# Five norms of an audio tower: the inverse root from VectorE's reciprocal and ScalarE's square root

## The chip, the cores and the metric

The kernel runs on all 8 cores of one Trainium2 chip, one program for all, each core with its own slice of the positions and no exchange between cores. The metric is the device time in microseconds of the slowest core.

## What is computed

The reference is an audio tower of depth one. The samples (8 x 120000) go through seven strided convolutions with 128 channels (taps 10, 3, 3, 3, 3, 2, 2), each followed by a layer norm over the channels and an exact GELU. A last norm and a projection to 192 give 374 tokens for each of 8 batches. One attention block over the tokens of a position (12 heads of 16) and one mixture of 8 experts with a shared one follow, each behind a norm and each added to its input.

```python
for w, g, b, s in zip(conv_ws, ln_gs, ln_bs, strides):
    h = _conv1d(h, w, s)
    h = jnp.swapaxes(h, -2, -1)
    h = _fp32_layernorm(h, g, b)
    h = jnp.swapaxes(h, -2, -1)
    h = jax.nn.gelu(h, approximate=False)
...
out = norm_h @ proj_w + proj_b
...
h = h + _L0_attn_ref(_layernorm(h, axis=-1), ...)
h = h + _L0_ffn_ref(_layernorm(h, axis=-1), ...)
```

## The kernel before, in words

Two blocks of engine programs follow each other: `conv_tower` (layers 0 to 5) and `tokens_part` (layer 6, tokens, attention, experts). All engines meet between the two. Matmuls use high and low float16 halves of weights and activations; the weights are centred ahead, so that a norm needs only the variance.

The tower runs in steps of 4096 positions. In a step each unit (half of a group of tiles) goes through the same relay. TensorE convolves into PSUM tile `Y` (L613). VectorE takes `bn_stats` (L872), makes the inverse root of the variance, and multiplies `Y` into `T` (`scale`, L888). TensorE transposes it into a bank `E` (L635), ScalarE applies GELU with gain and bias (L1084), and the result is split into a high and a low half. In the steady steps ScalarE or VectorE makes the high half (L403, L405) and GpSimd the low one (L441). Behind the last full step (`STEPS`) there is a tail of three steps with one unit left in flight at a time. In it VectorE makes both halves straight from the bank: step `STEPS + 1` ends layer 3 (units `(G3, 0)` for layer 3, `(G3, 1)` for what layers 4 and 5 can already do), `STEPS + 2` is layer 4, `STEPS + 3` layer 5.

The inverse root is nine small VectorE instructions, most of them waiting for the one before through a semaphore. In the tower they are `rsqrt_ops` (L789 to L797), on 8 columns; in the token part `rsqrt` (L1747 to L1756), on 4. The first adds the epsilon, the second makes a guess from the bits, the others are two Newton steps. Five norms each stand alone in such a relay: `norm(G3, n + 1)` and `norm(G3, n + 2)` in the tail (layers 4 and 5), and in the token part layer 6, the last norm, and the norm behind the attention's output product. (A sixth, of the tokens ahead of attention, shares its steps with the norms of the values, in `rsqrt_with_values`, L1723 to L1738.)

ScalarE's order in the tail is written by hand: for each unit the halos kept (`keep_halo`, L431, which waits for the convolution), then `split(n)`, then GELU. `split` makes high halves of the expert weights (L1109): seven ahead of unit `(G3, 1)` in step `STEPS + 1`, two (`w3b`, `w2a`) ahead of the same unit in step `STEPS + 2`. GpSimd makes the low halves behind them in the same order (L1211), then those of two small matrices. ScalarE works from a table that holds one set of functions, loaded by its own instruction (ACT_TABLE_LOAD). The program puts small calls on one element ahead of some of them, so that the load comes early: GELU at the start (L1069), Exp ahead of the keys (L1643), Sigmoid behind the last Exp (L1681). Silu's load comes with its first call (L1702).

While TensorE waits in these relays it runs matmuls whose results nobody reads (`keep_busy`, `keep_warm`, L663 and L1378), so many at each place by the table `FILL`.

Of the kernel before, what the change touches and what calls it, by code (L numbers as in the profile page):

```python
# [75 lines left out]
SPLIT_STEPS = {STEPS + 1: [0, 1, 2, 3, 4, 5, 6], STEPS + 2: [7, 8]}  # L76
# [7 lines left out]
FILL = {"projection": 4, "layer 3 norm": 5, "layer 3 gelu": 4, "layer 4 norm": 12, "layer 4 gelu": 9, "layer 5 norm": 11, "layer 5 gelu": 6,  # L84
        "layer 6 norm": 13, "token norm": 9, "layer 6 gelu": 3, "last norm": 12, "experts norm": 6, "experts input": 3}
# [44 lines left out]
def half_tiles(g, s, b):  # L130
    return [n for n, _, _ in tiles_of(g, s) if n // 4 == b]
# [94 lines left out]
def conv_tower(nc, d, keep):  # L226
# [3 lines left out]
    with ctx:  # L230
        def sb(name, shape, dt=f32):
            return ctx.enter_context(nc.sbuf_tensor(name, shape, dt))
# [4 lines left out]
        def sem(name):  # L237
            return ctx.enter_context(nc.semaphore(name))
# [26 lines left out]
        probe = sb("gelu_table_probe", [1, 2])  # L265
# [67 lines left out]
        tail_link = sem("tail_link")  # L333
        row_link = sem("w0_rows_link")
# [465 lines left out]
        def _(dve):  # L800
# [257 lines left out]
            norm(G3, n + 1)  # L1058
            finish(UNIT[G3, 1], n + 1)
            norm(G3, n + 2)  # L1060
            finish(UNIT[G3, 1], n + 2)

        @block.scalar
        def _(act):
# [40 lines left out]
            def split(n):  # L1105

                act.wait_ge(raw_in, 16 * sum(len(list(raw_pieces(w, srcs))) for w, (srcs, _, _) in zip(raw, splits)))
                for k in SPLIT_STEPS.get(n, []):
                    nc.scalar.activation(splits[k][1][:], raw[k][:], ACT.Copy).then_inc(split_high, 1)  # L1109
# [9 lines left out]

            for n in range(STEPS + 1, STEPS + 4):  # L1120
                for u in units_at(n):
                    if UNITS[u] == (G3, 1):
                        if n == STEPS + 1:
                            keep_projection()
                            keep_halo(act, 3, n, G3, half_count(G3, n, 1))
                        keep_halo(act, 4, n, G3, half_count(G3, n, 1))
                        split(n)
                    gelu(u, n)
                    if not vector_high(u, n - BEHIND[u]):
                        high_half(act, u, n)  # L1130
                if n == STEPS + 1:

                    act.wait_ge(qkv_made, 1)
                    nc.scalar.activation(M[:, 0:D], join_q, ACT.Copy).then_inc(qkv_kept, 1)
                    nc.scalar.activation(MH[:, 0:D], join_q, ACT.Copy).then_inc(qkv_high, 1)
                    act.wait_ge(qkv_made, 2)
                    nc.scalar.activation(bias[:, 0:D], join_bias_q, ACT.Copy).then_inc(bias_rounded, 1)
                    act.wait_ge(qkv_made, 3)
                    nc.scalar.activation(bias[:, D:3 * D], join_bias_kv, ACT.Copy).then_inc(bias_rounded, 1)
                    act.wait_ge(qkv_made, 4)  # L1140
                    nc.scalar.activation(M[:, D:3 * D], join_kv, ACT.Copy).then_inc(qkv_kept, 1)
                    nc.scalar.activation(MH[:, D:3 * D], join_kv, ACT.Copy).then_inc(qkv_high, 1)
                    act.wait_ge(join_in, 16 * JOIN_LOADS)
                    nc.scalar.activation(JH[:], wt["proj"][:], ACT.Copy).then_inc(proj_high, 1)
# [4 lines left out]
        def _(pool):  # L1149
# [56 lines left out]

            for n in sorted(SPLIT_STEPS):
                for k in SPLIT_STEPS[n]:
                    _, hi, lo = splits[k]
                    pool.wait_ge(split_high, k + 1)  # L1210
                    nc.gpsimd.tensor_tensor(lo[:], raw[k][:], hi[:], ALU.subtract)  # L1211
# [45 lines left out]
KEPT = (4, 5)  # L1257
MIX_BANKS = (0, 1, 2)
# [17 lines left out]
TOKEN_SIGNALS = ("z_low z_v z_a tiny y6 t6 e6 h6 fl_in fl_t fl_e z pj h0 r2 padded qkv v_s k_s q_s mask vn_f vn vn_h vn_r v_split p_high p_high_a p_low kt kt_s qt qb vt vt_s vv ex "  # L1276
# [3 lines left out]
def tokens_part(nc, keep, wt, out, S, link, out_left):  # L1280
# [3 lines left out]
    with ctx:  # L1284
        def sb(name, shape, dt=f32):
            return ctx.enter_context(nc.sbuf_tensor(name, shape, dt))
# [55 lines left out]
        tiny = sb("table_probe", [1, 2])  # L1342
# [277 lines left out]
        def _(act):  # L1620
            A = nc.scalar.activation

            act.wait_ge(S["e6"], 1)

            A(h6[:].rearrange("c (g b j) -> c b g j", g=GROUPS, b=BATCH),
              B[2][:, 0:NTOK].rearrange("c (b g j) -> c b g j", g=GROUPS, b=BATCH), ACT.Gelu, scale=gain_s[:, 6:7], bias=gains[:, 14:15]).then_inc(S["h6"], 1)
            act.wait_ge(S["fl_e"], 2)
# [14 lines left out]
            act.wait_ge(S["tiny"], 1)  # L1642
            A(tiny[:, 1:2], tiny[:, 0:1], ACT.Exp)  # L1643
# [37 lines left out]
            A(tiny[:, 1:2], tiny[:, 0:1], ACT.Sigmoid)  # L1681
# [5 lines left out]

            for n, some in enumerate((slice(0, 2), slice(2, 3))):
                cols, wide = slice(some.start * TOK, some.stop * TOK), slice(0, (some.stop - some.start) * TOK)
                act.wait_ge(S["yt"], 2 * some.stop)  # L1690
                A(YH[:, cols], B[NORMED_BANKS[n][0]][:, wide], ACT.Copy).then_inc(S["yh"], 1)
                A(YS[0:D2, cols], B[NORMED_BANKS[n][1]][0:D2, wide], ACT.Copy).then_inc(S["yh"], 1)
# [14 lines left out]
        def _(dve):  # L1707
# [33 lines left out]
            def rsqrt(spare, source, n, low=None, eps=None, factor=1.0, dst=None, done=None):  # L1741
                bank, at = spare
                x, xy, a = (B[bank][:, at + k * n:at + (k + 1) * n] for k in range(3))
                y0, xs, y1 = (t[:, 0:n] for t in rt)
                y1 = y1 if dst is None else dst
                if low is not None:
                    chained(v.tensor_scalar(x, source, low, eps, ALU.max, ALU.add))  # L1747
                chained(v.tensor_scalar(y0.bitcast(i32), x.bitcast(i32), -0.5, MAGIC, ALU.mult, ALU.add))

                chained(v.tensor_tensor(xy, x, y0, ALU.mult))  # L1750
                v.scalar_tensor_tensor(a, xy, NEWTON1[0], y0, ALU.mult, ALU.mult)
                chained(v.tensor_tensor(xs, x, y0, ALU.mult))
                v.scalar_tensor_tensor(y0, a, NEWTON1[1], y0, ALU.add, ALU.mult)
                chained(v.scalar_tensor_tensor(xy, a, NEWTON1[1], xs, ALU.add, ALU.mult))
                chained(v.scalar_tensor_tensor(a, xy, NEWTON2[0] * factor, y0, ALU.mult, ALU.mult))
                last = v.scalar_tensor_tensor(y1, a, NEWTON2[1] * factor, y0, ALU.add, ALU.mult)  # L1756
                chained(last) if done is None else last.then_inc(done, 1)
                return y1
# [13 lines left out]
            r = rsqrt((0, NTOK), squares, 4, 0.0, EPS_SUM)  # L1772
# [9 lines left out]
            r = rsqrt((3, NTOK), squares, 4, 0.0, EPS_SUM)  # L1782
# [114 lines left out]
            r = rsqrt((KEPT[1], NTOK), squares, 4, 0.0, D * 1e-5, math.sqrt(D))  # L1897
# [224 lines left out]
```

## Time and profile before

| what | us |
|---|---|
| median of the runs | 262.78 |
| lowest of the runs | 262.06 |
| the profiled execution, device time | 262.55 |
| its span on the slowest core (core 3) | 260.8 |
| spans of the eight cores | 256.6 to 260.8 |

The span runs from the first to the last instruction of one core; the device time holds 1.75 us around it. Times in the rows below are us from the start of core 3's span. The tower ends at 189.4, and the token part takes the other 71 us.

### The profile page before, as it was taken

What the parts mean: (1) busy time and instruction counts of PE and PEld (TensorE: products, weight loads), DVE (VectorE), ACT (ScalarE), POOL (GpSimd) and SP (SyncE); (2) the same over time, 40 slices, a digit from 0 to 9 for tenths busy, and PEclk for the clock granted to TensorE, in tenths of its full rate; (3) what the DMA queues carried; (4) which work ended last, traced back from release to release, by engine and by line L of the source; (5) the groups of instructions that cost most, each with busy time, mean ns of one, the idle gap of its engine ahead of it and who ended that gap; (6) DMA issues with size and microseconds to landing.
All of it is one profiled execution on the core that took longest, in us unless ns stands there. A gap on an engine that the chain in (4) does not pass through costs nothing. (4 is left out here: it accounts for less than half of the span.)

```text
span 260.8 us, 7089 instructions; the slowest of 8 cores (256.6 to 260.8 us)
## 1 busy us (share of the span) xinstructions
PE 239.0 (92%) x2664; PEld 183.9 (71%) x2664; DVE 208.8 (80%) x722; ACT 157.3 (60%) x297; POOL 140.9 (54%) x164
## 2 busy tenths in 40 slices
PE   6999998999899999999998989899998996969994
PEld 2465967996898989899978987555354674836673
DVE  2586889999898998899875998966568968877975
ACT  2108689299668949877895763657112697625440
POOL 1513579659948857886886754293770050003351
PEclk9555899999999999999999999999999999599999
DMA  5601131014013103001700000000000000000001
GB/s 107 172 13 34 33 113 36 21 47 122 5 39 101 49 21 112 2 3 40 209 3 4 4 3 0 3 1 0 0 3 0 3 1 1 4 3 0 0 3 47
DMA packets 7555, 8.87 MB, mean 34 GB/s; under 512 B 1909, under 2 KB 6208, under 8 KB 7520
## 3 DMA queue, kind: packets, MB, share of 16 engines
q1 hardware_dynamic: 7326, 8.25, 11.2%
q8 instruction: 21, 0.34, 0.5%
q10 hardware_dynamic: 194, 0.16, 0.4%
q14 instruction: 14, 0.11, 0.1%
HBM read 6.76 MB, written 0.29 MB: 27 GB/s over the span
## 5 line engine op out<-in xcount | busy, mean ns | idle before, releaser
L441 POOL TENSOR_TENSOR act<-gelu,act 128x512 f16<-128x512 f32 (+2 forms) x91 | 94.9, 1050 | 46.3 <-ACT act L405 35.4
L613 PE MATMUL Y<-conv_w_high,act 128*128 128x128 f16 x1104 | 105.4, 221 | 4.1 <-POOL act L441 3.6
L613 PE MATMUL Y<-conv_w_low,act 128*128 128x128 f16 x552 | 97.3, 221 | 0.0
L613 PEld LDWEIGHTS Y<-conv_w_high,act 128*128 128x128 f16 x1104 | 88.5, 99 | 8.3 <-POOL act L441 5.7
L1084 ACT ACTIVATE gelu<-E,ident_and_gains,gain_scaled 128x512 f32<-128x512 f32 (+2 forms) x91 | 68.4, 759 | 41.8 <-PE E L657 22.0
L613 PEld LDWEIGHTS Y<-conv_w_low,act 128*128 128x128 f16 x552 | 54.6, 99 | 4.5 <-issue 0.9
L405 ACT ACTIVATE act<-gelu 128x512 f16<-128x512 f32 (+2 forms) x81 | 48.9, 610 | 0.8 <-POOL act L433 0.5
L872 DVE BATCH_NORM_STATS2 stats<-Y 128x6 f32<-128x256 f32 x96 | 36.4, 419 | 6.8 <-PE Y L613 6.5
L888 DVE TENSOR_TENSOR scaled<-Y,rsqrt_g 128x512 f32<-128x512 f32 (+3 forms) x49 | 30.6, 658 | 0.8
L635 PE MATMUL E<-ident_and_gains,scaled 128*128 128x128 f32 x186 | 28.7, 276 | 2.7 <-DVE scaled L888 2.3
L1993 POOL TENSOR_TENSOR hidden_low<-hidden,hidden_high 128x384 f16<-128x384 f32 x9 | 8.4, 931 | 35.4 <-ACT hidden_high L1704 35.4
L635 PEld LDWEIGHTS E<-ident_and_gains,scaled 128*128 128x128 f32 x186 | 20.5, 141 | 7.2 <-DVE scaled L888 4.7
L657 PE MATMUL E<-windows_stacked,w_stacked 120*128 120x512 f16 x44 | 17.2, 392 | 0.7 <-ACT gelu L1084 0.7
L663 PE MATMUL Y<-conv_w_high 128*128 128x512 f16 (+1 forms) x64 | 14.7, 369 | 0.0
L1084 ACT ACTIVATE E<-E,ident_and_gains,gain_scaled 128x512 f32<-128x512 f32 (+2 forms) x9 | 5.1, 596 | 11.8 <-PE E L635 11.8
L1378 PE MATMUL bank<-conv_w_high 128*128 128x512 f16 x46 | 11.1, 384 | 0.0
L1704 ACT ACTIVATE hidden_high<-hidden 128x384 f16<-128x384 f32 x9 | 4.7, 523 | 9.6 <-DVE hidden L1908 9.6
L663 PEld LDWEIGHTS Y<-conv_w_high 128*128 128x128 f16 x64 | 6.1, 99 | 5.7 <-issue 0.5
L1983 POOL TENSOR_TENSOR values_and_one<-values_as_they_come,attn_scale 128x576 f32<-128x576 f32 x1 | 1.1, 1146 | 14.9 <-DVE values_normed_halves L1831 14.9
L530 PE MATMUL Y<-idle_work 128*128 128x512 f16 x17 | 7.6, 579 | 1.2 <-DVE idle_work L809 1.2
L1917 DVE SCALAR_TENSOR_TENSOR resid<-bank,cw,resid 128x192 f32<-128x192 f32 x24 | 8.4, 411 | 0.2
L1841 DVE TENSOR_TENSOR weights_turned_low<-bank,weights_turned_high 128x336 f16<-128x336 f32 x12 | 5.9, 505 | 2.6 <-ACT bank L1671 2.6
(420 smaller groups left out, 441.7 us busy)
## 6 DMA issues: line engine op xcount, KB each, us to landing
windows_stacked<-windows_high_low SPq DMA_DIRECT2D x33, 40.0 KB
raw<-in_w SPq DMA_DIRECT2D x6, 192.0 KB, 2.8
raw<-in_w SPq DMA_DIRECT2D x12, 96.0 KB, 2.7
windows<-in_x SPq DMA_DIRECT2D x22, 40.0 KB
raw<-in_w SPq DMA_DIRECT2D x3, 288.0 KB, 3.5
conv_w<-in_wconv SPq DMA_DIRECT2D x1, 640.0 KB, 6.0
conv_w<-in_wconv SPq DMA_DIRECT2D x2, 192.0 KB, 3.9
w_qkv<-in_wqkv SPq DMA_DIRECT2D x1, 288.0 KB
```

Of the source, the lines that this page charges most:

```text
L405: ins = nc.scalar.activation(dst, src, ACT.Copy)
L441: ins = ops.tensor_tensor(act_cols(layer, 1, col, cols, s), gelu_place(u, n)[:, c:c + cols], act_cols(layer, 0, col, cols, s), ALU.subtract)
L613: last = nc.tensor.matmul(Y[YPAIR[g]][:, n, :], src[:, part, c:c + 255:2], wt_part[:, w + tap, :], start=(k == 0), stop=(k == 3 * taps - 1))
L635: last = nc.tensor.transpose(E[bank_of(u, n)][:, t * 128:t * 128 + 128], T[YPAIR[g]][:, place, :], ident[:])
L657: nc.tensor.matmul(E[bank_of(u, n)][:], W0P[:, c % 4, :], S[:, c // 4, :], start=True, stop=True)\
L663: nc.tensor.matmul(dst, WH[:, 0, :], WH[:, 0:tiles, :].rearrange("p t c -> p (t c)"), start=True, stop=True)
L872: made = nc.vector.bn_stats(stats[:, p, :], pair)
L888: nc.vector.tensor_tensor(T[YPAIR[g]][:, p, :], Y[YPAIR[g]][:, p, :], group_root[g][5][:, p].unsqueeze(2).to_broadcast([128, len(places), ...
L1084: ins = nc.scalar.activation(gelu_place(u, n)[:, c:c + cols], E[bank_of(u, n)][:, c:c + cols], ACT.Gelu, scale=gain_s[:, layer:layer + 1], ...
L1378: nc.tensor.matmul(B[7][:], WH[:, 0, :], WH[:, 0:COLS // CH, :].rearrange("p t c -> p (t c)"), start=True, stop=True)
L1917: ins = v.scalar_tensor_tensor(h0[:, g, :], pair(out_banks(n), g), cw[:, g, e:e + 1], h0[:, g, :], ALU.mult, ALU.add)
L1993: nc.gpsimd.tensor_tensor(UL[:, n, :], U[n % 2][:], UH[:, n, :], ALU.subtract).then_inc(S["hid_low"], 1)
```

## The change

The inverse root of five norms becomes three instructions on two engines. VectorE adds the epsilon and takes the reciprocal, ScalarE takes the square root of that (with a factor of 192 inside the root for the output norm), and VectorE waits for it and scales. ScalarE gets small calls of Sqrt, Gelu and Sigmoid on one element around each, so the table is changed ahead of each root and changed back behind it (the square root of the last norm is followed, as before, by the early call of Exp). The high halves of `w3b` and `w2a` move from step `STEPS + 2` to step `STEPS + 1`, ahead of the GELU of unit `(G3, 0)`. Four entries of `FILL` fall by three each. The sixth norm, the ones of the steady steps and layer 3's stay as they are.

```diff
-SPLIT_STEPS = {STEPS + 1: [0, 1, 2, 3, 4, 5, 6], STEPS + 2: [7, 8]}
+SPLIT_UNITS = {(G3, 1): [0, 1, 2, 3, 4, 5, 6], (G3, 0): [7, 8]}
...
-FILL = {"projection": 4, "layer 3 norm": 5, "layer 3 gelu": 4, "layer 4 norm": 12, "layer 4 gelu": 9, "layer 5 norm": 11, "layer 5 gelu": 6,
-        "layer 6 norm": 13, "token norm": 9, "layer 6 gelu": 3, "last norm": 12, "experts norm": 6, "experts input": 3}
+FILL = {"projection": 4, "layer 3 norm": 5, "layer 3 gelu": 4, "layer 4 norm": 9, "layer 4 gelu": 9, "layer 5 norm": 8, "layer 5 gelu": 6,
+        "layer 6 norm": 10, "token norm": 9, "layer 6 gelu": 3, "last norm": 9, "experts norm": 6, "experts input": 3}
...
-            norm(G3, n + 1)
-            finish(UNIT[G3, 1], n + 1)
-            norm(G3, n + 2)
-            finish(UNIT[G3, 1], n + 2)
+            for k in (1, 2):
+                dve.wait_ge(y_ready[G3], half_count(G3, n + k, 1))
+                statistics(G3, n + k, half_tiles(G3, n + k, 1), link[G3], norm_links[G3])
+                x, over = group_root[G3][0:2]
+                norm_links[G3][0] += 1
+                nc.vector.tensor_scalar(x, every_square, 0.0, EPS_SUM, ALU.max, ALU.add).then_inc(link[G3], 1)
+                dve.wait_ge(link[G3], norm_links[G3][0])
+                nc.vector.reciprocal(over, x).then_inc(tail_over, 1)
+                dve.wait_ge(tail_root, k)
+                scale(G3, n + k, 1)
+                finish(UNIT[G3, 1], n + k)
...
+            def root(n):
+
+                k = n - STEPS - 1
+                nc.scalar.activation(probe[:, 2 * k:2 * k + 1], probe[:, 0:1], ACT.Sqrt)
+                act.wait_ge(tail_over, k)
+                nc.scalar.activation(group_root[G3][5], group_root[G3][1], ACT.Sqrt).then_inc(tail_root, 1)
+                nc.scalar.activation(probe[:, 2 * k + 1:2 * k + 2], probe[:, 0:1], ACT.Gelu)
+
             for n in range(STEPS + 1, STEPS + 4):
                 for u in units_at(n):
                     if UNITS[u] == (G3, 1):
...
                         keep_halo(act, 4, n, G3, half_count(G3, n, 1))
-                        split(n)
+                    if n == STEPS + 1 and UNITS[u] in SPLIT_UNITS:
+                        split(UNITS[u])
+                    if n > STEPS + 1:
+                        root(n)
                     gelu(u, n)
...
+            inverse = [B[bank][:, NTOK + 4:NTOK + 8] for bank in ROOT_BANKS]
+
+            def root(n, factor=1.0):
+
+                act.wait_ge(S["over"], n)
+                A(rt[2][:], inverse[n - 1], ACT.Sqrt, scale=factor).then_inc(S["root"], 1)
+
+            act.wait_ge(S["tiny"], 1)
+            A(tiny[:, 2:3], tiny[:, 0:1], ACT.Sqrt)
+            root(1)
+            A(tiny[:, 3:4], tiny[:, 0:1], ACT.Gelu)
             act.wait_ge(S["e6"], 1)
...
+            A(tiny[:, 4:5], tiny[:, 0:1], ACT.Sqrt)
+            root(2)
             act.wait_ge(S["fl_e"], 2)
...
-            A(tiny[:, 1:2], tiny[:, 0:1], ACT.Sigmoid)
+            A(tiny[:, 6:7], tiny[:, 0:1], ACT.Sqrt)
...
+            root(3, float(D))
+            A(tiny[:, 7:8], tiny[:, 0:1], ACT.Sigmoid)
...
+            def one_over_root(source, eps):
+
+                bank = B[ROOT_BANKS[roots_taken[0]]]
+                chained(v.tensor_scalar(bank[:, NTOK:NTOK + 4], source, 0.0, eps, ALU.max, ALU.add))
+                v.reciprocal(bank[:, NTOK + 4:NTOK + 8], bank[:, NTOK:NTOK + 4]).then_inc(S["over"], 1)
+                roots_taken[0] += 1
+                dve.wait_ge(S["root"], roots_taken[0])
+                return rt[2]
...
-            r = rsqrt((0, NTOK), squares, 4, 0.0, EPS_SUM)
+            r = one_over_root(squares, EPS_SUM)
...
-            r = rsqrt((3, NTOK), squares, 4, 0.0, EPS_SUM)
+            r = one_over_root(squares, EPS_SUM)
...
-            r = rsqrt((KEPT[1], NTOK), squares, 4, 0.0, D * 1e-5, math.sqrt(D))
+            r = one_over_root(squares, D * 1e-5)
```

## Rows read from the trace of the kernel before

**Rows 1.** The page: the chain that ended last, by engine.

```profile
PE 10%; DVE 10%; ACT 5%; issue 1%; DVEq 0%
```

**Rows 2.** The chain in order of time, 189 to 236 us (start, us, what).

```profile
189.42 1.18 PE bank L1392 x18
...
191.42 0.18 DVE bank L1747
...
192.96 0.57 DVE normed_tokens L1773
...
194.16 0.68 ACT h L1625
...
196.33 0.18 DVE bank L1747
...
229.69 0.18 DVE bank L1747
...
231.23 0.49 DVE xn L1899
...
232.62 0.39 ACT y_high L1691
```

**Rows 3.** Timeline, VectorE (start, us, engine, line, operation, out<-in, count, [idle before]).

```profile
179.45 0.17 DVE L789 TENSOR_SCALAR Y<-stats 128x8 f32<-128x8 f32 x1
...
181.03 0.56 DVE L888 TENSOR_TENSOR scaled<-Y,rsqrt_g 128x384 f32<-128x384 f32 x1
...
185.56 0.17 DVE L789 TENSOR_SCALAR Y<-stats 128x8 f32<-128x8 f32 x1
...
187.15 0.29 DVE L888 TENSOR_TENSOR scaled<-Y,rsqrt_g 128x128 f32<-128x128 f32 x1
```

**Rows 4.** Timeline, ScalarE, layer 3 to the gate.

```profile
174.76 0.75 ACT L1084 ACTIVATE E<-E,ident_and_gains,gain_scaled 128x512 f32<-128x512 f32 x1 [2.99 <-PE E L635]
...
178.65 0.21 ACT L431 ACTIVATE act<-act 128x2 f16<-128x2 f16 x1 [1.05 <-PE Y L613]
178.76 1.15 ACT L1109 ACTIVATE w_w3b_high<-raw 128x1152 f16<-128x1152 f32 x1
179.81 1.63 ACT L1109 ACTIVATE w_w2a_high<-raw 128x1728 f16<-128x1728 f32 x1
182.22 0.89 ACT L1084 ACTIVATE E<-E,ident_and_gains,gain_scaled 128x256 f32<-128x256 f32 x2 [0.78 <-PE E L635]
187.92 0.43 ACT L1084 ACTIVATE E<-E,ident_and_gains,gain_scaled 128x128 f32<-128x128 f32 x1 [4.81 <-PE E L635]
...
201.72 0.71 ACT L1641 ACTIVATE values_as_they_come<-bank 128x384 f32<-128x384 f32 x2
202.45 1.28 ACT L1643 ACT_TABLE_LOAD   x1
203.74 0.20 ACT L1643 ACTIVATE table_probe<-table_probe 1x1 f32<-1x1 f32 x1
...
235.17 0.19 ACT L1697 ACTIVATE sc<-bank 128x24 f32<-128x24 f32 x1 [0.99 <-PE bank L1573]
```

**Rows 5.** Groups of instructions of VectorE: its reciprocals (busy us, mean ns).

```profile
L1861 DVE RECIPROCAL one_over_sum<-bank 128x12 f32<-128x12 f32 x3 | 0.7, 228 | 0.3 <-PE bank L1514 0.3
...
L1954 DVE RECIPROCAL wsum<-wsum 128x3 f32<-128x3 f32 x1 | 0.2, 176 | 0.0
```

**Rows 6.** Timeline, GpSimd, its last instruction ahead of the token part.

```profile
186.97 0.55 POOL L1217 TENSOR_TENSOR proj_low<-w_proj,proj_high 128x192 f16<-128x192 f32 x1
```

**Rows 7.** Timeline, TensorE, the fills of the layer 4 norm.

```profile
178.45 2.75 PE L663 MATMUL Y<-conv_w_high 128*128 128x512 f16 x12
```

**Rows 8.** Busy us of each engine by stretch; PEclk is the granted clock.

```profile
178.40:189.40 11.00, 9.79 (x52) 4.29 (x50) 6.55 (x29) 4.11 (x6) 7.56 (x5) 1.00 0.00 0
...
216.00:222.00 6.00, 3.60 (x35) 2.18 (x32) 5.24 (x13) 4.96 (x15) 0.00 (x0) 1.00 0.01 3
222.00:224.00 2.00, 1.98 (x75) 2.00 (x76) 1.93 (x6) 1.98 (x4) 0.00 (x0) 0.59 0.03 8
```

More of the change, by code:

```diff
@@ L264, in conv_tower @@
         H.append(H5)
-        probe = sb("gelu_table_probe", [1, 2])
+        probe = sb("gelu_table_probe", [1, 6])
         p_mean = sb("proj_mean", [128, 1])
@@ L333, in conv_tower @@
         tail_link = sem("tail_link")
+        tail_over = sem("tail_over_done")
+        tail_root = sem("tail_root_done")
         row_link = sem("w0_rows_link")
@@ L1103, in _, with split @@
             high_half(act, 15, STEPS)
-            def split(n):
+            def split(kind):
                 act.wait_ge(raw_in, 16 * sum(len(list(raw_pieces(w, srcs))) for w, (srcs, _, _) in zip(raw, splits)))
-                for k in SPLIT_STEPS.get(n, []):
+                for k in SPLIT_UNITS[kind]:
                     nc.scalar.activation(splits[k][1][:], raw[k][:], ACT.Copy).then_inc(split_high, 1)
@@ L1205, in _ @@
                 step(n)
-            for n in sorted(SPLIT_STEPS):
-                for k in SPLIT_STEPS[n]:
+            for kind in SPLIT_UNITS:
+                for k in SPLIT_UNITS[kind]:
                     _, hi, lo = splits[k]
@@ L1257 @@
 KEPT = (4, 5)
+ROOT_BANKS = (0, 3, KEPT[1])
 MIX_BANKS = (0, 1, 2)
@@ L1272, in out_banks @@
     return (1, 3) if n == NFE - 1 else ((4, 5), (6, 7))[n % 2]
-TOKEN_SIGNALS = ("z_low z_v z_a tiny y6 t6 e6 h6 fl_in fl_t fl_e z pj h0 r2 padded qkv v_s k_s q_s mask vn_f vn vn_h vn_r v_split p_high p_high_a p_low kt kt_s qt qb vt vt_s vv ex "
+TOKEN_SIGNALS = ("z_low z_v z_a tiny over root y6 t6 e6 h6 fl_in fl_t fl_e z pj h0 r2 padded qkv v_s k_s q_s mask vn_f vn vn_h vn_r v_split p_high p_high_a p_low kt kt_s qt qb vt vt_s vv ex "
                  "s0 s0in ex0 p0t p0_high p0_low av o ot ot_s ot_l op xn yt yh yl gate sig f1 f3 silu gated hid_high hid_low fo acc square v_raw vt_v").split()
@@ L1341, in tokens_part @@
         UL = sb("hidden_low", [128, NFE, NTOK], f16)
-        tiny = sb("table_probe", [1, 2])
+        tiny = sb("table_probe", [1, 8])
         block = ctx.enter_context(nc.Block())
@@ L1641, in _ @@
                 A(raw[:, some, :], values(bank, some), ACT.Copy).then_inc(S["v_raw"], 1)
-            act.wait_ge(S["tiny"], 1)
-            A(tiny[:, 1:2], tiny[:, 0:1], ACT.Exp)
+            A(tiny[:, 5:6], tiny[:, 0:1], ACT.Exp)
             act.wait_ge(S["r2"], 1)
@@ L1739, in rsqrt_with_values @@
                 return u1
[L1741 to L1758, printed above, removed]
+            roots_taken = [0]
+            def one_over_root(source, eps):
[5 more added lines that the diff above has]
+                return rt[2]
             halves = stats[:].rearrange("p a (t x) -> p (a t) x", x=3)
```

## The prediction

> **What bounds the kernel now.** I read the page's chain first, then the chain in order of time, then the timelines of VectorE and ScalarE. The chain that ended last spends 10% each on TensorE and VectorE and 5% on ScalarE [rows 1]. That is little more than a quarter of the span, because it can only be followed back to 189.42, where the two blocks meet [rows 2]. Behind that point no engine is full. The reader should see a relay: VectorE's nine small instructions from 191.42 to 192.96, TensorE's transposes, ScalarE's GELU at 194.16, and the next norm at 196.33 [rows 2]. Hand-offs between engines are short: the scaling ends at 193.53 and, by the chain, TensorE follows in 0.04. The tail of the tower, 178 to 189, has the same shape [rows 3, 4] although the chain does not reach it. One unit is in flight, each engine waits for the one before, and ScalarE's two GELUs at 182.22 and 187.92 were both released by TensorE's transposes. So whatever shortens a link of these five relays moves the end, unless ScalarE has something else to do at that moment. That is the question here, because the change gives ScalarE twelve table loads where it had four.
>
> **The inverse root itself.** Before: from the epsilon step to the scaling 179.45 to 181.03 = 1.58 and 185.56 to 187.15 = 1.59 in the tail [rows 3], 191.42 to 192.96 = 1.54 and 229.69 to 231.23 = 1.54 in the token part [rows 2]. The last norm has the same instructions as the latter; I take 1.54. After: the epsilon step stays (0.17 and 0.03 to the next, 0.20). A reciprocal takes 176 ns on 3 columns and 228 ns on 12 [rows 5]; for 4 columns I take 0.18 and for 8 columns 0.20. No row shows Sqrt. The nearest is ScalarE's smallest call from a bank, 128x24 in 0.19 [rows 4], and the far end is its call on 128x128 with gains, 0.43 [rows 4]. I take 0.19, as 4 and 8 columns are nearer to 24. Two hand-offs of 0.04 and 0.03. Sum 0.66 in the tail and 0.64 in the token part. If ScalarE is free, a norm gains 0.92 or 0.90. With 0.43 for the root it is 0.24 less each.
>
> **The table loads.** A load takes 1.28. It began at 202.45, 0.02 behind the end of the call before (201.72 + 0.71), and its first use began at 203.74, 0.01 behind its own end [rows 4]. A small call is 0.20 long and lets the next start after 0.11, as the halo at 178.65 did for the call at 178.76 [rows 4]. So a switch costs 1.30 until the first small call and 1.41 until real work. Now each place, in before's times:
>
> - Layer 4. The halo ends at 178.86, the load runs to 180.16, the root could start at 180.27. Its input is there at 179.45 + 0.20 + 0.20 + 0.04 = 179.89, so ScalarE is late by 0.38. The root ends at 180.46 and scaling starts at 180.49 instead of 181.03: 0.54 gained. The load of Gelu then runs to 181.77 and GELU can start at 181.88. Its data would be there at 182.22 - 0.54 = 181.68. GELU gains 0.34, not 0.92.
> - Layer 5. ScalarE's two GELUs of layer 4 end at 183.11; the load of Sqrt and the small call are over by 184.6, long before the input at 185.97. The root ends at 186.19, the load of Gelu at 187.49, GELU at 187.60. Its data would be there at 187.00. GELU gains 0.32.
> - Layer 6. The load starts with the block at about 189.5 and is done by 191.1; the input is there at 191.42 + 0.20 + 0.18 + 0.04 = 191.84. The root ends at 192.03, Gelu is loaded at 193.33, and GELU starts at 193.44. Its data would be there at 194.16 - 0.90 = 193.26. Gain 0.72.
> - Last norm. GELU ends at 194.84, Sqrt is ready by 196.3, its input comes at 196.75. Gain 0.90. The calls behind it up to the keys need no new table if the small set also has Identity, Square and Copy, as Gelu's and Exp's had here. Exp's load stays where it was, under VectorE's work.
> - Output norm. Sqrt is loaded behind the last Exp, where Sigmoid was. The root ends at 230.30, Sigmoid's load at 231.60, and the copy of `y` can start at 231.71, as its data comes at 232.62 - 0.90 = 231.72. Gain 0.90.
>
> Sum 0.34 + 0.32 + 0.72 + 0.90 + 0.90 = 3.18. So in the three places with a GELU behind the norm it is no longer VectorE's link that ends last but the load back to Gelu, by 0.20, 0.60 and 0.18.
>
> On this the Trainium skill speaks against the change: ScalarE: Activation LUTs, section What ACT_TABLE_LOAD costs, puts a switch at 1283 ns plus about 1380 ns of drain, some 2.66 us. The trace has the same load, and no drain behind or ahead of it. By the page's figure the sum would be a loss of 4.9 in place of the gain.
>
> **The two high halves.** In before, `w3b` and `w2a` hold ScalarE from 178.76 to 181.44 [rows 4], which cost nothing, as its GELU came at 182.22. Left there, they would put the load of Sqrt behind 181.44 and the root at 182.85, 2.6 later than forecast, and layer 4 would lose 2.2 instead of gaining 0.34. Moved, they run in ScalarE's idle time of 2.99 ahead of the GELU at 174.76, which begins at 171.77 [rows 4]. They need 1.05 + 1.63 = 2.68 and end at 174.45. So they fit with 0.3 to spare, and cost nothing. No DMA moves. GpSimd's low halves follow earlier by about 4; its last instruction ahead of the token part ends at 187.52 [rows 6], ahead of the layer 5 GELU's end at 188.35 [rows 4], so it was not what the blocks waited for, and now is less so.
>
> **The fills.** Each is about 0.21 (a 128x512 matmul at full clock; twelve take 2.75 with the last one's length [rows 7]), three less is 0.64 in a wait that gets shorter by 0.54 to 0.90. In layer 4 eight tenths of the room is still filled. In layer 5 eight fills end within 0.1 of the transposes' new start, and that is covered by the load of Gelu. I cost them at nothing. What they could change is the granted clock. It stood at 1.00 through 178.4 to 189.4 with TensorE busy 9.79 of 11.0, and fell (0.59 in the 2 us behind 222) after a stretch in which it was busy 3.60 of 6 [rows 8]. With six fills less in a stretch 0.66 shorter, TensorE would be busy 8.5 of 10.3, far nearer to the first than to the second. I expect no new fall.
>
> **Sum.** The profiled execution had 262.55; 262.55 - 3.18 = 259.37. The median of the runs shown is 262.78, 0.23 above it, so the forecast is 259.6. The span should be 257.6. A change of 2% (5.3) is about what a measurement of this kernel can tell from none.
>
> **Rivals.**
>
> 1. The root's turn through ScalarE costs more than the nearest rows. With 0.43 for the root at all five places and a load that starts a little later, 5 x 0.24 = 1.2 and 0.3 go: 261.1. For it: no row shows Sqrt. Against: hand-offs and small calls are uniform in this trace. A missing Copy or Square in Sqrt's table would belong here too, one load of 1.3 that mostly lies in idle time of ScalarE.
> 2. A switch costs two loads' length, not one, 2.57 (the drain, or a load that waits for something). Point from which it decides: as soon as the switch back to Gelu takes over 1.6 to 2.1, the norm loses. Layer 4: load to 181.43, root to 181.73, Gelu to 184.32, GELU 184.43, +2.21. Layer 5: root to 186.19, GELU 188.87, +0.95. Layer 6: Sqrt only ready at 192.2, root to 192.4, GELU 195.1, +0.9. Last norm: Sqrt ready at 197.5, root to 197.7, -0.12. Output: 232.98 for 232.62, +0.36. Sum +4.3: 267.1. Against it stand the rows at 202.45 and 203.74. The page named above would make it 267.7.
> 3. The granted clock falls in the tail, since fills were taken out and ScalarE's lateness opens gaps. Layer 6's 18 matmuls of 1.18 [rows 2] double, and three sets of transposes (0.63, 0.48 and 0.63 between VectorE's scaling and ScalarE's start) lose up to 0.45 each: +2.5, so 262.1. Against: the busy shares above.
> 4. All five norms gain in full, as the load back is covered after all (the data of GELU comes later than I place it, or a load is started sooner): 5 x 0.91 = 4.55, 258.2. Against: 1.28 is longer than the 1.2 and 0.8 between root and GELU in layers 4 and 5.
>
> **Chances.** Forecast 0.66 (its own range 258.8 to 260.6), rival 1 0.13, rival 2 0.05, rival 3 0.09, rival 4 0.07. The range 258.2 to 262.3 holds the forecast, the first rival and most of the third; it leaves out rival 2 and half of rival 4. Faster by over 2% (under 257.5) 0.03, within 2% 0.94, slower (over 268.0) 0.03: most of rival 2 lies within.
>
> **What would show it.** Right: VectorE's epsilon step to scaling 0.64 to 0.66 in four of the norms and near 1.04 in layer 4; twelve rows of ACT_TABLE_LOAD of 1.28 in place of four; the GELUs of layers 4, 5 and 6 starting right behind a small call, not released by TensorE; `w3b` and `w2a` between 171.7 and 174.5, and the GELU behind them still near 174.76; the clock 1.00 to the stretch near 219. Wrong: a gap behind a load, a thirteenth load, at Identity, Square or Copy, the GELU near 174.8 late, or the granted clock below 1 between 178 and 205.

## The result, and the profile after

The changed kernel takes 259.25 us (median of four runs, 258.86 to 259.35) against 262.65 for the kernel before beside it. One of the four runs of the kernel before was in a slower state of the chip (285.87) and is left out of the ratio; the other three have a median of 262.53. The ratio is 0.9874, 95% interval 0.9855 to 0.9893, so 3.3 us less, and within 2%. The profiled execution took 259.22 (before 262.55); its span on the slowest core, now core 0, is 257.4 (before 260.8). The page gives the span and the chain by engine; the shares have hardly moved [rows 1]:

```profile
span 257.4 us, 7050 instructions; the slowest of 8 cores (253.9 to 257.4 us)
...
DVE 9%; PE 9%; ACT 5%; issue 1%; DVEq 0%
```

The timeline of ScalarE (start, us, engine, line, operation, tiles, [idle before and releaser]) from layer 3 to the GELU of layer 5, answers to [rows 4]:

```profile
171.96 1.18 ACT L1118 ACTIVATE w_w3b_high<-raw 128x1152 f16<-128x1152 f32 x1
173.01 1.66 ACT L1118 ACTIVATE w_w2a_high<-raw 128x1728 f16<-128x1728 f32 x1
175.04 0.75 ACT L1093 ACTIVATE E<-E,ident_and_gains,gain_scaled 128x512 f32<-128x512 f32 x1 [0.37 <-PE E L637]
...
178.93 0.21 ACT L433 ACTIVATE act<-act 128x2 f16<-128x2 f16 x1 [1.05 <-PE Y L615]
179.16 1.28 ACT L1132 ACT_TABLE_LOAD   x1
180.45 0.20 ACT L1132 ACTIVATE gelu_table_probe<-gelu_table_probe 1x1 f32<-1x1 f32 x1
180.56 0.15 ACT L1134 ACTIVATE rsqrt_g<-Y 128x8 f32<-128x8 f32 x1
180.73 1.28 ACT L1135 ACT_TABLE_LOAD   x1
182.03 0.20 ACT L1135 ACTIVATE gelu_table_probe<-gelu_table_probe 1x1 f32<-1x1 f32 x1
182.13 0.85 ACT L1093 ACTIVATE E<-E,ident_and_gains,gain_scaled 128x256 f32<-128x256 f32 x2
...
185.89 0.18 ACT L1134 ACTIVATE rsqrt_g<-Y 128x8 f32<-128x8 f32 x1 [1.40 <-DVE Y L1067]
186.09 1.28 ACT L1135 ACT_TABLE_LOAD   x1
187.38 0.20 ACT L1135 ACTIVATE gelu_table_probe<-gelu_table_probe 1x1 f32<-1x1 f32 x1
187.49 0.40 ACT L1093 ACTIVATE E<-E,ident_and_gains,gain_scaled 128x128 f32<-128x128 f32 x1
```

The reader should see two things. The root of layer 4 has no idle time before it: its input, a reciprocal that ended at 180.16, had waited for the load. The GELUs at 182.13 and 187.49 start with no idle time behind a small call, where before both were released by TensorE. The loads are now the last link, as forecast. Nothing is hidden around a load of 1.28: it begins 0.02 behind the end of the call before (180.71 to 180.73), and the small call begins 0.01 to 0.02 behind its end.

VectorE's timeline, layer 4 and layer 6 to the last norm, answers to [rows 3] and to the chain of [rows 2]:

```profile
179.73 0.17 DVE L1065 TENSOR_SCALAR Y<-stats 128x8 f32<-128x8 f32 x1
179.94 0.22 DVE L1067 RECIPROCAL Y<-Y 128x8 f32<-128x8 f32 x1
180.75 0.56 DVE L890 TENSOR_TENSOR scaled<-Y,rsqrt_g 128x384 f32<-128x384 f32 x1 [0.59 <-ACT rsqrt_g L1134]
...
190.87 0.17 DVE L1781 TENSOR_SCALAR bank<-tstats 128x4 f32<-128x4 f32 x1
191.07 0.19 DVE L1782 RECIPROCAL bank<-bank 128x4 f32<-128x4 f32 x1
191.50 0.56 DVE L1800 TENSOR_TENSOR normed_tokens<-bank,t_rsqrt 128x384 f32<-128x384 f32 x1 [0.24 <-ACT t_rsqrt L1649]
191.98 1.74 DVE L1803 CAST ident_f<-ident_and_gains 128x128 f16<-128x128 f32 x1
...
194.38 0.43 DVE L1792 BATCH_NORM_STATS2 tstats<-bank 128x6 f32<-128x256 f32 x1
```

From the epsilon step to the scaling it is 1.02 in layer 4 and 0.63 in layer 6 (179.73 to 180.75, 190.87 to 191.50). The cast of 1.74 is new, and the prediction had nothing of it.

To see where the time went I took the same marks from the timelines of all eight cores and the median over the cores. They agree within 0.02 except where a spread stands:

| stretch | before | after | difference | forecast |
|---|---|---|---|---|
| GELU of layer 3 to the halo of layer 4 | 3.89 | 3.89 | 0 | 0 |
| halo to GELU of layer 4 | 3.57 | 3.20 | -0.37 | -0.34 |
| to GELU of layer 5 | 5.70 | 5.36 | -0.34 | -0.32 |
| to VectorE's first clear of the token part | 1.53 | 1.41 | -0.12 | 0 |
| to the statistics of layer 6 | 1.17 | 1.17 | 0 | 0 |
| to GELU of layer 6 | 3.54 | 2.82 | -0.72 | -0.72 |
| to the statistics of the last norm | 1.38 | 1.49 | +0.11 | 0 |
| to `z_high` on ScalarE | 3.49 | 2.58 | -0.91 | -0.90 |
| to the output norm's epsilon step | 30.68 (30.27 to 30.69) | 30.41 (30.34 to 30.70) | | 0 |
| to the copy of `y` | 2.93 | 2.03 | -0.90 | -0.90 |
| to the end | 28.11 (28.09 to 28.18) | 28.03 (27.98 to 28.10) | -0.08 | 0 |

Without the attention stretch, the sum from the GELU of layer 3 to the copy of `y` goes from 27.19 to 23.96 in the median of the cores: 3.23 less, where 3.18 were forecast. The attention stretch is 30.2 to 31.2 in all kernels of this study and on each kernel's own cores, and the GELU of layer 3 begins at 171 to 175 from core to core. These two decide which core is the slowest and by how much, so each stage is read from all cores, and an edit of 0.3 us is seen in the table before it is seen in the time. The last 0.08 have no cause that I found.

### The profile page after: what moved, and what is told of

It is laid out like the page before. It is cut to its first block and busy times, and to the rows that moved or that the text cites. A ratio compares the mean times of both kernels' runs of the same rounds, so it can differ in the third digit from the quotient of the medians.

```text
span 257.4 us, 7050 instructions; the slowest of 8 cores (253.9 to 257.4 us)
## 1 busy us (share of the span) xinstructions
PE 235.8 (92%) x2652; PEld 182.5 (71%) x2652; DVE 205.0 (80%) x687; ACT 169.6 (66%) x318; POOL 141.0 (55%) x164
## 5 line engine op out<-in xcount | busy, mean ns | idle before, releaser
L665 PE MATMUL Y<-conv_w_high 128*128 128x512 f16 (+1 forms) x58 | 13.3, 368 | 0.0
L1399 PE MATMUL bank<-conv_w_high 128*128 128x512 f16 x40 | 9.6, 379 | 0.0
L665 PEld LDWEIGHTS Y<-conv_w_high 128*128 128x128 f16 x58 | 5.4, 98 | 5.0 <-issue 0.5
L405 DVE CAST act<-E 128x512 f16<-128x512 f32 (+2 forms) x9 | 4.3, 495 | 4.3 <-ACT E L1093 4.3
```

What stands on the lines that cost most here:

```text
L665: nc.tensor.matmul(dst, WH[:, 0, :], WH[:, 0:tiles, :].rearrange("p t c -> p (t c)"), start=True, stop=True)
L1399: nc.tensor.matmul(B[7][:], WH[:, 0, :], WH[:, 0:COLS // CH, :].rearrange("p t c -> p (t c)"), start=True, stop=True)
```

## The experiments

My theory was that each norm is as short as the later of two chains allows, VectorE's root or ScalarE's two loads, and that a switch costs its load and nothing else. The rivals that the result left open: a hidden extra per switch that the shorter root pays for, the fills, the moved weights, and the cast of 1.74 as the cause of the last norm's +0.11. All ratios are to the kernel before.

**1. The roots without a change of table.** Four roots and the small calls before them take Copy in place of Sqrt (the output norm keeps its root). This kernel leaves the square root out of the four norms.

```diff
-nc.scalar.activation(group_root[G3][5], group_root[G3][1], ACT.Sqrt).then_inc(tail_root, 1)
+nc.scalar.activation(group_root[G3][5], group_root[G3][1], ACT.Copy).then_inc(tail_root, 1)
...
-            A(tiny[:, 2:3], tiny[:, 0:1], ACT.Sqrt)
+            A(tiny[:, 2:3], tiny[:, 0:1], ACT.Copy)
```

> Leaves out the square root of four norms (layers 4, 5, 6 and the last): ScalarE copies the reciprocal, at the same places and sizes, so no table is changed there; the output norm is as in the changed kernel. Theory (the way back to Gelu's table is the last link in layers 4, 5 and 6, hand-offs are cheap): the GELU of layer 4 starts 0.55 sooner behind the halo, that of layer 5 0.58 sooner behind it, that of layer 6 0.18 sooner, and they are released by TensorE again. But the 0.18 of layer 6 is lost again, since VectorE's cast of the identity ends only with GpSimd's two mask instructions: together 1.1, 258.1 us. Rival (the switches are hidden or cheap, and the turn through ScalarE costs the time): under 0.3 sooner, 259.0 us. Rival on the cast (slow by itself): 1.3, 257.9 us.

Measured: 258.09, ratio 0.9834 (0.9811 to 0.9856). ScalarE's timeline, layer 4, core 7:

```profile
178.80 0.21 ACT L433 ACTIVATE act<-act 128x2 f16<-128x2 f16 x1 [1.06 <-PE Y L615]
178.91 0.19 ACT L1132 ACTIVATE gelu_table_probe<-gelu_table_probe 1x1 f32<-1x1 f32 x1
180.05 0.18 ACT L1134 ACTIVATE rsqrt_g<-Y 128x8 f32<-128x8 f32 x1 [0.95 <-DVE Y L1067]
180.12 0.19 ACT L1135 ACTIVATE gelu_table_probe<-gelu_table_probe 1x1 f32<-1x1 f32 x1
181.46 0.89 ACT L1093 ACTIVATE E<-E,ident_and_gains,gain_scaled 128x256 f32<-128x256 f32 x2 [1.15 <-PE E L637]
```

The loads around the root are gone, and the GELU again waits for TensorE. Halo to GELU is 2.66 (0.54 less than after), GELU to GELU in the next layer 4.72 (0.64 less), statistics to GELU in layer 6 2.63 (0.19 less): the loads cost 0.54, 0.64 and 0.19 where 0.58, 0.60 and 0.18 were worked out. But only 1.00 of these 1.37 reached the stages' sum. The blocks met 0.18 later behind the GELU of layer 5, and the last norm's statistics came 0.20 later behind the GELU of layer 6. So two more limits lie right behind the loads; experiments 2 to 4 are on these.

**2. GpSimd's masks later.** GpSimd makes the attention's two masks only once the flattened `h` is there, so that nothing of its work lies beside the cast.

```diff
             pool.wait_ge(S["tiny"], 1)
+            pool.wait_ge(S["fl_in"], 1)
```

> GpSimd's two mask instructions wait for the transposes of the last norm (later by some 3 us, nobody needs them before 203). Theory (VectorE's cast of the identity, 1.74 us in the changed kernel, waits until they end): the cast takes 0.2 to 0.25, the statistics of the last norm follow the GELU by 1.37 as before and not 1.49, 0.1 us in all, 259.1 us. Rival (the cast is slow for another reason): it stays at 0.8 or more, and the time stays 259.25.

Measured: 258.77, ratio 0.986 (0.9837 to 0.9883). The cast of the identity on VectorE, and GpSimd's two masks, come from the timelines of core 3 (before), core 0 (changed) and core 5 (this kernel). Before, the cast and then the masks:

```profile
193.43 0.84 DVE L1776 CAST ident_f<-ident_and_gains 128x128 f16<-128x128 f32 x1
```

```profile
191.95 2.24 POOL L1973 TENSOR_TENSOR values_normed_halves<-w_near_v,no_bias 128x576 f16<-128x576 f32 x2
```

The masks in the changed kernel, whose cast is shown above (191.98, 1.74 long):

```profile
191.39 2.24 POOL L2000 TENSOR_TENSOR values_normed_halves<-w_near_v,no_bias 128x576 f16<-128x576 f32 x2
```

This kernel, the cast and then the second mask:

```profile
191.39 0.22 DVE L1803 CAST ident_f<-ident_and_gains 128x128 f16<-128x128 f32 x1
...
193.66 0.43 DVE L1792 BATCH_NORM_STATS2 tstats<-bank 128x6 f32<-128x256 f32 x1 [1.42 <-PE bank L1424]
```

```profile
193.70 2.25 POOL L2001 TENSOR_TENSOR values_normed_halves<-w_near_v,no_bias 128x576 f16<-128x576 f32 x2 [2.87 <-PE bank L1424]
```

The same cast takes 0.22 with GpSimd idle, and the statistics then wait for TensorE. Beside the masks it takes whatever is left of them: before, it ended at 194.27 and the masks at 194.19; after, at 193.72 and 193.63. Both times it ends 0.08 to 0.09 behind them, though it starts earlier in the changed kernel. From VectorE's first clear to the cast it is 3.98 before and 3.08 after, while the masks start 2.50 and 2.49 behind that clear: so 0.90 less in VectorE's part turned 0.84 into 1.74. GELU to statistics is 1.35, 0.14 less than after. The cause of the +0.11 is shown.

**3. The casts first.** The three casts go ahead of the wait for layer 6's matmuls, into VectorE's idle time, but there beside GpSimd's clears.

```diff
+            chained(v.tensor_copy(ident16[:], ident[:]))
+            chained(v.tensor_copy(near_l[:], wt["near_l"][:]))
+            chained(v.tensor_copy(near_r[:], wt["near_r"][:]))
             dve.wait_ge(S["y6"], 1)
...
-            chained(v.tensor_copy(ident16[:], ident[:]))
-            chained(v.tensor_copy(near_l[:], wt["near_l"][:]))
-            chained(v.tensor_copy(near_r[:], wt["near_r"][:]))
```

> VectorE's three casts (identity and two mask factors) stand ahead of its wait for layer 6, where it idles for 1 us. If GpSimd's clears, which only write, leave the cast alone: the casts take about 0.8 together inside the idle time, and the kernel is at 259.1 us. If the cast waits for them too: it ends at block start + 2.5, the statistics of layer 6 start 2.1 us late, 261.3 us.

Measured: 262.05, ratio 0.9983 (0.9965 to 1.0001). VectorE, then GpSimd, core 6:

```profile
189.31 0.96 DVE L1797 CAST ident_f<-ident_and_gains 128x128 f16<-128x128 f32 x1
...
190.31 0.58 DVE L1798 CAST same_position_left<-w_near_l 17x128 bf16<-17x128 f32 x1
190.93 1.24 DVE L1799 CAST same_position_right<-w_near_r 17x384 bf16<-17x384 f32 x1
192.20 0.43 DVE L1792 BATCH_NORM_STATS2 tstats<-bank 128x6 f32<-128x256 f32 x1
```

```profile
189.13 1.06 POOL L1993 MEMSET keys<- 128x1152 f32 x1 [5.02 <-POOLq L230]
190.13 0.69 POOL L1994 MEMSET values_and_one<- 128x612 f32 x1
190.76 1.13 POOL L1995 MEMSET queries<- 16x1152 f32 x1
```

Each cast is held by a clear that reads nothing: they end at 190.27, 190.89 and 192.17, the clears at 190.19, 190.82 and 191.89. The statistics of layer 6 come 1.82 later on seven cores (2.1 expected). On core 4 they come 4.32 later, because the first cast is held through all three clears and both masks, VectorE and then GpSimd:

```profile
186.04 4.71 DVE L1797 CAST ident_f<-ident_and_gains 128x128 f16<-128x128 f32 x1
```

```profile
188.43 2.24 POOL L1999 TENSOR_TENSOR values_normed_halves<-w_near_v,no_bias 128x576 f16<-128x576 f32 x2
```

It ends at 190.75, the masks at 190.67. The rest of the loss has another cause. TensorE stood idle for 1.74 (4.24 on core 4) ahead of layer 6's transposes. On three cores the granted clock stayed at 1.00, and there the sum of the stages is 25.57, 1.61 more than in the changed kernel. On the other five it fell (0.93, 0.50 and 0.72 in the 2 us stretches from 194 to 200 on core 6), nine fills took 3.34 to 3.77, and the sum is 26.68 to 26.81, and 29.96 on core 4.

**4. The fills of before.** The four counts in `FILL` back to 12, 11, 13 and 12.

```diff
-FILL = {"projection": 4, "layer 3 norm": 5, "layer 3 gelu": 4, "layer 4 norm": 9, "layer 4 gelu": 9, "layer 5 norm": 8, "layer 5 gelu": 6,
-        "layer 6 norm": 10, "token norm": 9, "layer 6 gelu": 3, "last norm": 9, "experts norm": 6, "experts input": 3}
+FILL = {"projection": 4, "layer 3 norm": 5, "layer 3 gelu": 4, "layer 4 norm": 12, "layer 4 gelu": 9, "layer 5 norm": 11, "layer 5 gelu": 6,
+        "layer 6 norm": 13, "token norm": 9, "layer 6 gelu": 3, "last norm": 12, "experts norm": 6, "experts input": 3}
```

> The changed kernel with the four fill counts of before (12, 11, 13, 12). Theory: in layers 4 and 5 the three more fills run beside ScalarE's load and cost nothing; in layer 6 they end 0.35 behind the scaling, in the last norm 0.4 behind it: together 0.6, 259.9 us, and the granted clock is 1.00 from 178 to 205 with either count. Rival (the fills cost nothing, as TensorE takes them in the wait): 259.25. Rival (fewer fills cost clock in the changed kernel): below 259.2.

Measured: 259.41, ratio 0.9882 (0.9862 to 0.9901), not to be told from the changed kernel by its time. The stages show it: the blocks meet 0.14 later (1.55 for 1.41), layer 6 takes 0.31 more and the last norm 0.15 more, while the wait for the casts gives 0.11 back: 0.49 in sum. TensorE, layer 6, core 4:

```profile
189.67 2.97 PE L1399 MATMUL bank<-conv_w_high 128*128 128x512 f16 x13
192.48 0.49 PE L1404 MATMUL bank<-ident_and_gains,normed_tokens 128*128 128x128 f32 x3
```

Thirteen fills end behind the scaling and the transposes queue behind them. The granted clock is 1.00 with either count; the fills taken out did not lower it. So the cut of the fills is worth 0.49 and belongs to the change.

**5. The two high halves left in place.** `w3b` and `w2a` again ahead of layer 4's unit, as before, now ahead of its root.

```diff
-SPLIT_UNITS = {(G3, 1): [0, 1, 2, 3, 4, 5, 6], (G3, 0): [7, 8]}
+SPLIT_UNITS = {STEPS + 1: [0, 1, 2, 3, 4, 5, 6], STEPS + 2: [7, 8]}
...
-                    if n == STEPS + 1 and UNITS[u] in SPLIT_UNITS:
-                        split(UNITS[u])
+                    if UNITS[u] == (G3, 1) and n in SPLIT_UNITS:
+                        split(n)
                     if n > STEPS + 1:
                         root(n)
```

> The changed kernel with the two high halves (w3b, w2a) back behind the halo of layer 4. Theory: they hold ScalarE for 2.68, the load of Sqrt starts that much later, and the GELU of layer 4 starts 2.6 later, the rest as in the changed kernel: 261.8 us. Rival (GpSimd's low halves then end late too and hold the meeting of the blocks): GpSimd would end at 187.5 against 188.5, so nothing more. Rival (they cost nothing as before): 259.25.

Measured: 262.5, ratio 0.998 (0.9963 to 0.9998). Halo to GELU of layer 4 is 5.79, 2.59 more, as the prediction had it (2.6); on three cores it is 5.94. The blocks meet 1.41 behind the GELU of layer 5, as in the changed kernel, so GpSimd's later low halves hold nothing. In seven of eight cores more is lost, through the clock. TensorE and the busy windows of core 5 (columns: stretch, length, busy us of PE, PEld, DVE, ACT, POOL, granted clock, DMA share, GB/s):

```profile
181.66 0.55 PE L637 MATMUL E<-ident_and_gains,scaled 128*128 128x128 f32 x3 [3.10 <-DVE scaled L890]
182.05 3.53 PE L665 MATMUL Y<-conv_w_high 128*128 128x512 f16 x9
```

```profile
182.00:184.00 2.00, 2.00 (x8) 0.79 (x7) 0.65 (x3) 1.97 (x5) 2.00 (x2) 0.64 0.00 0
184.00:186.00 2.00, 2.00 (x11) 1.09 (x9) 0.59 (x2) 0.79 (x2) 1.52 (x2) 0.51 0.00 0
```

Nine fills, 2.10 at full clock in the changed kernel, take 3.53 behind an idle time of 3.10. The clock was at 0.51, the lower of its two levels (1.2 GHz), and the matmuls of layer 5 stand in line behind them. GELU of layer 4 to GELU of layer 5 is 5.91 to 6.28 in those cores for 5.36.

**6. The move alone.** The kernel before with `w3b` and `w2a` one layer sooner, its Newton roots kept.

```diff
-                        split(n)
+                    if n == STEPS + 1 and UNITS[u] in SPLIT_UNITS:
+                        split(UNITS[u])
```

> The kernel before with nothing but the two high halves moved to ahead of the GELU of layer 3. Theory: they fit in ScalarE's idle time there (0.3 to spare) and held nobody where they stood: ratio 1.000, 262.7 us, the layer 4 GELU 3.57 behind its halo as before. Rival (GpSimd's end was what the blocks waited for): up to 0.3 faster. Rival (they run into the GELU): slower by 0.3.

Measured: 262.91, ratio 1.0001 (0.9984 to 1.0019). The sum of the stages is 27.20, as before. The move alone gives nothing; with experiment 5, it is the condition for the root in layer 4.

**7. Layer 4's load ahead of the halo.** Sqrt is loaded before ScalarE waits for the halo, not behind it.

```diff
-                nc.scalar.activation(probe[:, 2 * k:2 * k + 1], probe[:, 0:1], ACT.Sqrt)
                 act.wait_ge(tail_over, k)
...
+                        if n > STEPS + 1:
+                            k = n - STEPS - 1
+                            nc.scalar.activation(probe[:, 2 * k:2 * k + 1], probe[:, 0:1], ACT.Sqrt)
                         keep_halo(act, 4, n, G3, half_count(G3, n, 1))
```

> The changed kernel with the small call of Sqrt ahead of layer 4's halo instead of behind it, so the load starts about 1 us sooner in ScalarE's idle time. Theory: the root of layer 4 starts as soon as the reciprocal is there (epsilon step to scaling 0.67, not 1.02), and the GELU 0.35 sooner: 258.9 us. Rival (the load is not what holds the root): no change, 259.25.

Measured: 259.33, ratio 0.9863 (0.9839 to 0.9888). Core 2:

```profile
178.32 1.28 ACT L1144 ACT_TABLE_LOAD   x1
...
179.72 0.20 ACT L433 ACTIVATE act<-act 128x2 f16<-128x2 f16 x1
180.61 0.18 ACT L1133 ACTIVATE rsqrt_g<-Y 128x8 f32<-128x8 f32 x1 [0.70 <-DVE Y L1067]
```

The root now waits for its input (0.70 idle) and not for the load. The halo is 0.37 later and halo to GELU 0.71 shorter, so the layer gains 0.34. That is below what the time can tell.

**8. One switch more.** A small call of Exp between the root of layer 5 and the small call of Gelu.

```diff
+                if k == 2:
+                    nc.scalar.activation(probe[:, 1:2], probe[:, 0:1], ACT.Exp)
                 nc.scalar.activation(probe[:, 2 * k + 1:2 * k + 2], probe[:, 0:1], ACT.Gelu)
```

> The changed kernel with one more small call, of Exp, between the root of layer 5 and the small call of Gelu. Theory: a switch is 1.28 + 0.02 and a small call 0.11: the GELU of layer 5 starts 1.4 us later and the whole kernel ends 1.4 later, 260.65 us. Rival (a switch costs more, as with a drain of its own): 2.7 later, 261.9. Rival (the GELU is held by its data): under 0.8 later.

Measured: 260.56, ratio 0.9915 (0.9884 to 0.9945). GELU of layer 4 to GELU of layer 5 is 6.86 for 5.36, on all cores: one load and one small call, 1.50 (1.4 expected), and no second 1.3. Three cores lose more behind it. TensorE and windows of core 7:

```profile
187.99 0.22 PE L1415 MATMUL bank<-conv_w_high,act 128*128 128x128 f16 x1 [2.30 <-PEq L230]
...
188.99 4.01 PE L1401 MATMUL bank<-conv_w_high 128*128 128x512 f16 x10
192.84 0.38 PE L1406 MATMUL bank<-ident_and_gains,normed_tokens 128*128 128x128 f32 x2
```

```profile
188.00:190.00 2.00, 2.00 (x21) 1.40 (x22) 0.90 (x5) 1.44 (x2) 2.00 (x3) 0.79 0.03 8
190.00:192.00 2.00, 2.00 (x6) 0.76 (x5) 1.73 (x4) 1.55 (x3) 2.00 (x3) 0.50 0.00 0
```

An idle time of 2.30, the clock at 0.50, ten fills in 4.01, and the transposes behind them: statistics to GELU of layer 6 is 4.18 for 2.82. On the five cores where the clock stayed at 1.00 it is 2.82.

**9. Masks later and the early load together,** the edits of 2 and 7.

> The changed kernel with both: the mask instructions later, and layer 4's load of Sqrt ahead of the halo. The two act on different links (0.14 in the last norm, 0.34 in layer 4), so they should add up: 0.48 less in the stages from layer 3's GELU to the copy of y, and 0.5 less time than the changed kernel on the same chip. Rival (one eats the other, as the cast did with layer 6's gain): 0.35 or less.

**10. The changed kernel once more,** beside it on the same chip.

> The changed kernel itself, on the chip of the other two: ratio 0.987 as before, 259.3 us. It is the mark that the others are held against.

Measured: 258.73, ratio 0.9855 (0.9834 to 0.9876), and 258.98, ratio 0.9846 (0.9823 to 0.987). The stages' sum is 23.46 and 23.96: the two edits add up to 0.50. The medians differ by 0.25 one way and the ratios by 0.0009 the other, both within the intervals. The changed kernel itself has 0.9846 here and 0.9874 in the result, so a difference of 0.003 in the ratio says nothing. I hold the gain for likely, from the stages of all cores, but as a time it is not shown.

**11. Two norms alone.** The kernel before with only the last norm and the output norm changed, the two with no GELU behind them, and the last norm's fills at 9.

```diff
-        "layer 6 norm": 13, "token norm": 9, "layer 6 gelu": 3, "last norm": 12, "experts norm": 6, "experts input": 3}
+        "layer 6 norm": 13, "token norm": 9, "layer 6 gelu": 3, "last norm": 9, "experts norm": 6, "experts input": 3}
...
-            r = rsqrt((3, NTOK), squares, 4, 0.0, EPS_SUM)
+            r = one_over_root(squares, EPS_SUM)
...
-            r = rsqrt((KEPT[1], NTOK), squares, 4, 0.0, D * 1e-5, math.sqrt(D))
+            r = one_over_root(squares, D * 1e-5)
```

> The kernel before with only the last norm and the output norm changed (and the last norm's fills 9): the two that have no way back to Gelu's table behind them. Theory: each gains its 0.90 in full, as the mask instructions start later against the cast here (0.84 as before, ended 0.6 ahead of the statistics): 1.8 less, 261.0 us, ratio 0.993. Rival (the gains come from the blocks as a whole, such as GpSimd's or the fills' share): less than 1.2.

Measured: 260.05, ratio 0.9902 (0.987 to 0.9934). These two stretches are 0.91 and 0.90 shorter, layer 6 0.06 longer, and layers 4 and 5 stay as they were; the sum of all stages is 1.74 less. The time says 2.6 less (1.7 to 3.4), more than the stages; in its profiled execution no core begins the GELU of layer 3 later than 173.1, where before has one at 174.76, and I read the gain from the stages. So over half of the gain comes from two norms of five, those where the load back does not stand in the path.

## Why the prediction was right, and where not

- **The inverse root itself.** Epsilon step to scaling was forecast at 0.66 and 0.64 and measured 0.67 in layer 5 and 0.63 in the token part. The unseen price, the root's, was taken at 0.19 and is 0.15 to 0.18; the reciprocal of 8 columns is 0.22 for 0.20. Rival 1 asked for 0.24 more per norm and did not come; nor did a load at Identity, Square or Copy.
- **The table loads.** Twelve loads of 1.28, none with a gap ahead or behind. The five terms 0.34, 0.32, 0.72, 0.90 and 0.90 came out at 0.37, 0.34, 0.72, 0.91 and 0.90. What the loads hold back was forecast at 0.60 in layer 5 and measured by experiment 1 at 0.64, in layer 6 at 0.18 and 0.19; in layer 4 at 0.58 (0.38 late at the root, 0.20 at the GELU) and 0.54. Rival 4, no loss at all, falls with that. (The input of layer 5's root, given as 185.97, is 186.00 by the prediction's own terms, and the sum goes by 186.00.)
- **A switch at twice its load** (rival 2) falls with the timeline of the changed kernel and with experiment 8, where one switch more cost 1.50 on every core. The Trainium skill, ScalarE: Activation LUTs, section What ACT_TABLE_LOAD costs, adds some 1380 ns of drain to each load. The load agrees, 1.28 here; the drain is in no row of this case.
- **The two high halves.** They ran at 171.96 to 174.67 and the GELU of layer 3 came 0.37 behind them, released by TensorE. GELU to halo stayed at 3.89. That they would cost 2.6 if left in place was right (2.59), but the prediction named only VectorE's and ScalarE's part of it: the clock then took up to 0.9 more between the GELUs of layers 4 and 5.
- **The fills.** This step, costed at nothing, missed in one place. It did not see that TensorE's own fills (6 behind the transposes, after the 11 ahead of them) were the last work before the two blocks meet: they ended at 189.12 before, VectorE at 189.00. With 8 in place of 11 and the rest of the layer shorter, VectorE is last, and 0.12 came for free. The fills of before put it back (experiment 4).
- **The last norm's start.** The prediction let the last norm's statistics follow the GELU at the old distance. The step that failed is the one that read the relay as held by hand-offs alone: VectorE's own three casts between the two norms were taken as cover of fixed length, though the first is as long as GpSimd's masks leave it. They cost 0.11 here, 0.20 where the GELU came sooner still (experiment 1), and nothing with the masks out of the way (experiment 2).
- **The granted clock.** In the profiled execution no core fell between 178 and 213. On core 0 TensorE was busy 8.27 of 10.10 in 178.7 to 188.8 (forecast 8.5 of 10.3), and its longest idle time was 0.80. Rival 3's mechanism is real: in experiments 3, 5 and 8 a fall followed idle times of 1.74 to 4.24, on 15 of 24 cores. A long idle time is not needed, though. On core 0 of experiment 1 the clock was 0.50 from 196 to 199, and on core 7 of experiment 6 from 200 to 203, and from 178 on TensorE had had no idle time there over 0.44; the attention stretch of these two is 31.14 and 31.16. What brings such a fall stays open, so the change is not shown to be free of it in every execution.

The two misses, -0.12 and +0.11, all but cancel, so the sum came out 0.05 from the forecast. That is partly luck: had only the second come, it would still have stayed inside the range. Of the 0.35 between 259.25 and 259.6, 0.25 is that the kernel before had 262.53 beside it, where the forecast started from 262.78. The rest is less than what the cores' own starts and the attention stretch move from run to run.

## What to carry to other kernels

Replacing a chain of small dependent instructions by a call on another engine is worth the chain less the later of two readinesses: that of the input, and that of the engine with its table loaded, in both directions. Place the load back first in the working; a norm with nothing behind it on that engine gains all of it, one with a GELU behind it 0.3 to 0.7 of 0.9. Then, with the stretch shorter, read again every instruction in it whose length was not its own, filler matmuls and casts beside another engine's work among them.

## What was not expected of the hardware

- **A cast of VectorE is held for as long as GpSimd works.** The float32 to float16 cast of 128x128 within SBUF took 0.22 alone, and 0.84, 0.96, 1.74 and 4.71 beside GpSimd, with its end each time 0.08 to 0.09 behind GpSimd's. It stood through both masks in the changed kernel and through five instructions on core 4 of experiment 3, while on core 6 one cast got in behind each clear. The Trainium skill, SBUF — State Buffer, section Who interferes with whom, says that VectorE's two-port modes and GpSimd take a shared port pair for a whole instruction and that the one that comes second is blocked fully. The trace agrees with the full block; here it lasted up to five of GpSimd's instructions in a row, and what decides where VectorE gets in again stays open. VectorE's work between PSUM and SBUF beside the same masks (0.56 for the scaling at 191.50) was not lengthened.
- **Fills turn against their purpose once the clock has fallen.** Ten took 4.01 and nine 3.53 at the lower level, where they take 2.32 and 2.10 at the upper in the changed kernel, and the work that they were to keep warm for stands behind them. An idle time of TensorE of 1.74 (experiment 3), 2.30 (experiment 8) and 3.10 (experiment 5) was followed by that in some cores and not in others of the same execution; what tells these cores apart stays open.
